# Twelve of sixteen batches of an expert layer combined inside the next stage

**Profile.** How to read it: one execution, slowest core, us unless ns; L and a number is a source line. 1 busy time by engine, 2 the same in 40 slices (tenths; PEclk the granted TensorE clock), 3 DMA queues, 4 the chain that set the end, 5 groups by cost and what they waited for, 6 DMA issues and landing times. The chain is left out here.

```text
span 3589.0 us, 74982 instructions
## 1 busy us (share of the span) xinstructions
PE 3165.8 (88%) x30324; PEld 2191.8 (61%) x30324; DVE 1804.1 (50%) x4518; ACT 1185.1 (33%) x2326; POOL 927.7 (26%) x771
## 2 busy tenths in 40 slices
PE   8886999999987878877777999779998899999989
PEld 3333555555666764655644555569997786566656
DVE  8887544543233463442386666543333663355543
ACT  1222323323223323221234556422222462144433
POOL 1000442442000000423426878611111210104001
PEclk9998999999989988988888999979999899999989
DMA  4223000000132020533601111068887200021100
GB/s 150 57 65 93 20 9 17 9 9 8 43 55 24 4 47 6 163 111 103 200 20 47 30 30 30 7 253 326 329 331 259 90 14 13 19 74 52 52 14 19
DMA packets 173982, 287.22 MB, mean 80 GB/s; under 512 B 79184, under 2 KB 144261, under 8 KB 164338
## 3 DMA queue, kind: packets, MB, share of 16 engines
q1 hardware_dynamic: 166194, 262.48, 23.5%
q0 software_dynamic: 7488, 20.46, 1.7%
HBM read 244.49 MB, written 28.48 MB: 76 GB/s over the span
## 5 line engine op out<-in xcount | busy, mean ns | idle before, releaser
L2646 PE MATMUL ps<-L_ffn_xsT,arena 128*128 128x128 f32 x2584 | 311.8, 280 | 20.2 <-DVE L_ffn_xsT L2445 16.1
L2646 PEld LDWEIGHTS ps<-L_ffn_xsT,arena 128*128 128x128 f32 x2584 | 303.6, 196 | 23.5 <-DVE L_ffn_xsT L2445 18.3
L161 POOL TENSOR_TENSOR rstd<-nsc,mhalf 112x4 f32<-112x4 f32 (+1 forms) x24 | 40.0, 1668 | 907.7 <-DVE nsc L154 906.7
L820 POOL TENSOR_TENSOR L_xattn_rn<-L_xattn_ss,mhalf 125x16 f32<-125x16 f32 (+1 forms) x64 | 185.6, 2901 | 258.6 <-DVE L_xattn_ss L883 258.6
L3329 POOL TENSOR_TENSOR L_xattn_pT<-L_xattn_pT,L_xattn_keep 125x678 int32<-125x678 int32 x128 | 190.2, 1507 | 71.5 <-ACT L_xattn_pT L3584 71.5
L2544 ACT ACTIVATE L_ffn_silu<-ps,arena 128x128 f32<-128x128 f32 x280 | 102.8, 367 | 269.0 <-PE ps L2646 253.7
L701 PE MATMUL ps<-L_attn_prod,arena 128*32 128x448 f32 (+28 forms) x672 | 158.9, 510 | 28.7 <-DVE L_attn_prod L510 28.4
L2454 DVE SCALAR_TENSOR_TENSOR L_ffn_hT<-ps,arena,L_ffn_silu 128x128 f32<-128x128 f32 x280 | 98.0, 351 | 155.5 <-ACT L_ffn_silu L2544 155.3
L2323 POOL DMA_INDIRECT L_ffn_rows_out<-L_ffn_ys,L_ffn_dest x78 | 79.5, 1020 | 339.6 <-DVE L_ffn_ys L2463 303.8
L997 PE MATMUL ps<-arena,L_xattn_cT 128*125 128x512 f32 x384 | 166.1, 592 | 0.0
L2659 PE MATMUL ps<-arena,L_ffn_hT 128*128 128x256 f32 x646 | 155.6, 385 | 0.1
(11 more groups left out here) (599 smaller groups left out, 6814.9 us busy)
## 6 DMA issues: line engine op xcount, KB each, us to landing
arena<-in_L_ffn_up SPq DMA_DIRECT2D x35, 2056.0 KB
arena<-in_L_ffn_down SPq DMA_DIRECT2D x35, 1152.0 KB
L_xattn_ctxT<-in_ctxT SPq DMA_DIRECT2D x48, 375.0 KB, 3.7
arena<-in_L_ffn_up SPq DMA_DIRECT2D x43, 384.0 KB
L_attn_a<-L_attn_skew SPq DMA_DIRECT2D x16, 784.0 KB, 5.1
L_xattn_ctx<-in_ctx SPq DMA_DIRECT2D x30, 375.0 KB
arena<-L_xattn_kp SPq DMA_DIRECT2D x64, 93.8 KB, 3.3
L_xattn_mask<-in_mask SPq DMA_DIRECT2D x32, 164.1 KB, 8.6
```

What stands on the lines that cost most here:

```text
L820: nc.gpsimd.tensor_tensor(rn[0:r, i], ss[0:r, i], core.mhalf[0:r, 0:H], ALU.pow).then_inc(po_r.step("root", i), 1)
L2646: ins = nc.tensor.matmul(ps[:, 2 + b % 4, half * TS:(half + 1) * TS], self.up(i % WU, k, half * HM + m), xsT[:, i % 2, k], start=(k == 0), ...
```

**Timings so far.**

| what | before |
|---|---|
| median of three executions | 3556.07 us (3554.3 to 3569.99) |
| profiled execution, its own time | 3591.05 us |
| span of the trace | 3589.0 us |
| PE (TensorE) busy | 3165.8 us, 88% |
| DVE (VectorE) busy | 1804.1 us, 50% |
| ACT (ScalarE) busy | 1185.1 us, 33% |
| POOL (GpSimd) busy | 927.7 us, 26% |
| 2780.00 to 2793.70: DVE busy, PE busy | 13.38 us, 0 us |

**Reference program.**

```python
def _L2_ffn_ref(x, router_w, router_b, w1, b1, w2, b2):
    logits = (x @ router_w.T + router_b) / TEMP
    topk_val, topk_idx = jax.lax.top_k(logits, K)
    weights = jax.nn.softmax(topk_val, axis=-1)
    xf = x.reshape(-1, d)
    outs = jax.vmap(_expert_ffn, in_axes=(None, 0, 0, 0, 0))(xf, w1, b1, w2, b2)
    outs = jnp.transpose(outs, (1, 0, 2))
    idx = topk_idx.reshape(-1, K)
    gathered = jnp.take_along_axis(outs, idx[:, :, None], axis=1)
    combined = (gathered * weights.reshape(-1, K, 1)).sum(axis=1)
    return combined.reshape(b, t, d)
...
x = x + _L2_ffn_ref(_layernorm(x, axis=-1), ...)
x = x + _L3_attn_ref(_layernorm(x, axis=-1), ...)
...
def _block(hs, ...):                      # in _L3_attn_ref
    h = _layernorm(hs, ln1_g, ln1_b)
    qkv = _student_linear(h, *ca)
    ...
    scores = jnp.where(causal, scores, jnp.asarray(-10000.0, scores.dtype))
    attn = jax.nn.softmax(scores, axis=-1)
    ...
    hs = hs + o
```

**Patch.** The third block's experts stage sets HERE = 1: it fetches and combines only the first group of four batches, works out its variances, and leaves both roots to the next stage; GpSimd's last work there is its last scatter. The other experts stage keeps HERE = NCH, and so all that it did. The shares move into a tile that outlives the stage (shares). The self-attention stage fetches groups 1 to 3 into y and a new tile (second) ahead of its prefetch, takes the two roots of the first four batches on GpSimd, combines batches 4 to 15 in pairs between its other VectorE work, and works out the variances and roots of batches 4 to 7 and 8 to 15 apart.

```diff
 class Experts:
+    HERE = NCH
...
-    def next_lead_pool(self, core):
-        pass
...
+        core.results = rows_out
...
-        s, e2, rden = sb("s", [T, K, NB]), sb("e2", [T, NB]), sb("rden", [T, NB])
+        s, e2, rden = core.shares, sb("e2", [T, NB]), sb("rden", [T, NB])
...
-            for g in range(NCH):
+            for g in range(self.HERE):
                 for k in range(K):
...
-            self.next_lead_pool(core)
-            norm_pool(core, lead, 0, U)
+            if self.HERE == NCH:
+                norm_pool(core, lead, 0, U)
...
-            for g in range(NCH):
+            for g in range(self.HERE):
                 if self.shared and g == NCH - 1:
...
 class L2Experts(Experts):
+    HERE = 1
...
-    def next_lead_pool(self, core):
-        twice_pool(core, self.twice, 0, U)
...
 class L3Self:
...
         @block.sync
         def _(sp):
+            for g in range(1, NCH):
+                for k in range(2):
+                    src = core.results[(k * NB + g * U) * T:(k * NB + (g + 1) * U) * T, :].rearrange("(u t) c -> t u c", t=T)
+                    to = second[:, (g - 1) * U:g * U, :] if k else core.y[0:T, g * U:(g + 1) * U, :]
+                    sp.dma_start(to, src).then_inc(fetched[g - 1], DMA)
             run.prefetch(sp)
...
+            for to, i in ((core.rstd2, 2), (core.rstd, 0)):
+                nc.gpsimd.tensor_tensor(to[:, 0:U], core.nsc[:, i, 0:U], core.mhalf[0:T, 0:U], ALU.pow).then_inc(root, 1)
             pool.wait_ge(ve_x.sem, ve_x.at(1, "h"))
...
             causal(0)
-            twice_pool(core, twice)
-            norm_pool(core, norm)
+            twice_pool(core, twice, U, 2 * U)
+            norm_pool(core, norm, U, 2 * U)
             for n in range(1, NB):
                 causal(n)
+                if n == U:
+                    twice_pool(core, twice2, 2 * U, NB)
+                    norm_pool(core, norm2, 2 * U, NB)
...
             def front(n):
                 if n == U:
                     dve.wait_ge(twice, 3)
+                if n == 2 * U:
+                    dve.wait_ge(twice2, 3)
...
+            def combined(c):
+                if c % 2 == 0:
+                    dve.wait_ge(fetched[c // 2], 2 * DMA)
+                for k in range(2):
+                    for u in range(2):
+                        n = U + 2 * c + u
+                        if k:
+                            dve.wait_ge(ve_c.sem, ve_c.at(c, "first", u))
+                        x = core.x[0:T, n, :]
+                        nc.vector.scalar_tensor_tensor(out=x, in0=second[:, n - U, :] if k else core.y[0:T, n, :], scalar=core.shares[:, k, n:n + 1], in1=x,
+                                                       op0=ALU.mult, op1=ALU.add).then_inc(ve_c.step("second" if k else "first", u), 1)
+                for u in range(2):
+                    dve.wait_ge(ve_c.sem, ve_c.at(c, "second", u))
+                    row_stats(core, dve, U + 2 * c + u).then_inc(ve_c.step("stats", u), 1)
+
+            dve.wait_ge(root, 1)
             front(0)
             front(1)
-            norm_vector(core, dve, norm)
-            twice_vector(core, dve, norm, twice)
+            combined(0)
             dve.wait_ge(run.arrived, run.loads)
             queries(0)
             front(2)
+            dve.wait_ge(root, 2)
             kept(0)
+            combined(1)
             shifted(0, 0)
             shifted(0, 1)
             queries(1)
             front(3)
+            dve.wait_ge(ve_c.sem, ve_c.at(1, "stats", 1))
+            norm_vector(core, dve, norm, U, 2 * U)
+            twice_vector(core, dve, norm, twice, U, 2 * U)
             dve.wait_ge(pe_b.sem, pe_b.at(0, "bias"))
             nc.vector.tensor_tensor(wo[0:1, 0, :], ps[0:1, 3, 0:D], self.bp.s0, ALU.add).then_inc(bias, 1)
             kept(1)
...
                 if i + 2 < NB:
                     kept(i + 2)
+                if i < U:
+                    combined(2 + i)
+                if i + 1 == U:
+                    dve.wait_ge(ve_c.sem, ve_c.at(1 + U, "stats", 1))
+                    norm_vector(core, dve, norm2, 2 * U, NB)
+                    twice_vector(core, dve, norm2, twice2, 2 * U, NB)
                 prepared(i)
                 if i >= 1:
                     divided(i - 1)
```

More of the change, by code:

```diff
@@ L68, in __init__ @@
         self.mhalf = sb("mhalf", [128, 16])
+        self.shares = sb("shares", [T, 2, NB])
         self.arena = [sb(f"arena{i}", [128, ARENA]) for i in range(2)]
@@ L4428, in build @@
         inverse, wide = sb("inverse", [T, 2, H]), sb("wide", [T, W])
+        second = sb("second", [T, NB - U, D])
+        fetched = [core.semaphore(f"fetched{g}") for g in range(1, NCH)]
+        norm2, twice2, root = (core.semaphore(t) for t in ("norm2", "twice2", "root"))
+        ve_c = Progress(core, "vector_combined", ("first", 2), ("second", 2), ("stats", 2))
         wqk = self.wide
@@ L4492, in kept @@
                     normed_rest(core, dve, norm)
+                if n == 2 * U:
+                    normed_rest(core, dve, norm2)
                 normed(core, core.y[0:T, n, :], n).then_inc(ve_y.step("y"), 1)
```

**Predicted.** VectorE was taken to bound the opening, then TensorE with VectorE close beside it. Gains of 12 and 0.5 us, less 0.5, 2 and 3.5, made 6.5 us gained: 3549.5 us, range 3540 to 3561.

**Effect.** The kernel needs nearly the same time, 0.38% less.

| what | before | after |
|---|---|---|
| median of 20 executions | 3562.3 us (3553.15 to 3576.49) | 3550.41 us (3539.44 to 3557.03) |
| ratio after / before | | 0.9962, 95% interval 0.9952 to 0.9972 |
| span of the trace | 3589.0 us | 3549.8 us |
| the stretch: start of the third block's last expert result to start of the last projection matmul of the self-attention | 222.6 us | 212.8 us |

A forecast was written before the change was run, and what follows sets the result against it.

The forecast's parts named there:

- a net 12 us at the opening (three groups, less one root): Self-attention opening: three later groups leave VectorE's path, 13.7 us; one GpSimd root of 1.22 us enters; net about 12 gained.
- a cost of 1.22 us: Self-attention opening: one root on GpSimd, now ahead of the first batch, adds 1.22 us to the path.
- 0.5 us from two transfers in the queue in place of eight: First fetch in the experts stage: may land 0.5 us sooner, with two transfers queued in place of eight.
- 0.5 us lost on the second group's fetch: Second group arrives near 2786, its first two batches end near 2788, against first queries near 2787.5: 0.5 us lost.
- the next two batches are free: Second group's next two batches: their combination falls into VectorE's 5.7 us wait for GpSimd and costs nothing.
- 2 us lost before the second scores: After the second group's batches: the statistics' arithmetic and the later roots hold up the second scores by 2 us.
- 3 to 4 us lost in the loop: Self-attention loop: four further pairs on VectorE, partly covered by its waits, cost 3 to 4 us in all.
- 2.3 us less the slack in each of four rounds: Loop: each pair costs VectorE 2.3 us, against 0.60 us before the division and about 1 us until TensorE's second turns.

**Why the prediction came out as it did.**

The prediction gave 3549.5 us, in a range of 3540 to 3561, with a gain of 6.5 us, and gave 0.91 to a time within 0.5% of before. Measured were 3550.41 us and a gain of 13.5 us (10.0 to 17.1). The time was met, and the change stayed within 0.5% (0.38%); the forecast gain was half of the measured one. The forecast started from 3556.07, the median of three executions of before; twenty gave 3562.3. That cancels most of what was missed in the gain: that the forecast time lies only 0.9 us from the measured one is luck.

**The main cause.** The time comes from the stage change, and two parts of the change make it together: twelve batches are combined, 13.5 us of VectorE's work, behind TensorE's work and in VectorE's own waits instead of ahead of them; and GpSimd's two roots of the first four batches move into the next stage, so that the end of GpSimd's work no longer holds up the stage change. From the first combination to the next stage's first normalised batch it was 19.5 us before and is 7.7 after; with the later losses, the stretch from the last expert result to the last projection went from 222.6 to 212.8 us. With the twelve batches combined in one stretch ahead of that first batch, and all else as changed, the stretch took 229.4 us and the kernel's ratio was 1.0001: no gain left; 5.9 us of that stretch are VectorE's wait for the transfers, which are issued later. With the roots put back into the experts stage, and all else as changed, the stretch took 219.5 us: 3.1 of the 9.8 us left (one execution).

**Step: a net 12 us at the opening (three groups, less one root).** Right: 11.83 us. But the price of the alternative was not seen. The prediction took the move of the first roots for a cost of 1.22 us. It is what makes the gain possible: with the two roots of the first four batches back on GpSimd at the end of the experts stage, 6.0 us passed between its last root and the stage change, and the first batch came 13.95 us after the first combination in place of 7.66. In the kernel before, such 6 us would lie hidden: the roots ended at 2782.40 and VectorE combined until about 2793.4. In the changed kernel GpSimd's last work of the stage is its last scatter (2736.64), long before VectorE is done at 2750.3.

**Step: 0.5 us from two transfers in the queue in place of eight.** Right: from the last expert result to the first combination 8.63 us, against 9.30; in seven traces with two transfers queued it was 8.5 to 8.8, in three with eight 9.1 to 9.6.

**Step: 0.5 us lost on the second group's fetch.** Not lost. From the issue of the group's first transfer (2750.59) to its use (2756.01) it was 5.4 us, where 6.0 were forecast, and the first queries came 6.03 us after the first batch, against 5.97. That the next two batches are free was right too: VectorE's wait ahead of its first maximum is 2.81 us now, 5.71 before.

**Step: 2 us lost before the second scores.** This is the term that was sized worst. The arithmetic of the variances is there (1.1 us on VectorE, 2769.68 to 2770.81) and holds up the second scores, but by 0.7 us: they begin 9.81 us after the first scores, where it was 9.08. And even that does not show in the sum, since the first scores came 0.6 us sooner after the first batch (9.14 us, against 9.76): TensorE's first product took 5.75 us, against 6.36, with a granted clock that rose from 0.50 (1.2 GHz) to 1.00 (2.4 GHz) sooner. The net loss is 0.1 us (18.95 us from the first batch to the second scores, against 18.84). That the clock paid was not forecast. It is no single trace's luck: the product took 5.75 to 6.16 us in the seven traces of kernels that combine only four batches ahead of the stage change, and 6.33 to 6.65 in the three that combine all sixteen. The shorter idling of TensorE ahead of it (16.9 us, against 29.4) is not the reason: with the twelve batches combined in one stretch after the stage change it had idled 34.2 us, and the product took 5.86. The reason stays open.

**Step: 3 to 4 us lost in the loop.** 2.5 us, right in kind: TensorE's second half of turns waits for the division behind pair, variances and scaling. But not 2.3 us less the slack in each of four rounds: the first two lost nothing (the gain stays at 11.7 us up to the scores of batch 4), since VectorE combines while it would otherwise wait for TensorE or for GpSimd's mask. The third lost 0.2 us, the fourth, which also has the variances of eight batches, 1.65, and the one behind it 0.6. Two attempts to take this away made it worse. With VectorE's division put ahead of the pair, the roots and so a mask came late, TensorE's clock fell to 0.50 in the wait, and the stretch took 217.1 us. With GpSimd's roots of the last eight batches left out, the mask ran beside VectorE's scaling, which took 3.20 us in place of 1.66, and the stretch took 216.7.

**What is open.** The ratio says 13.5 us (10.0 to 17.1), the stretch 9.8, which lies at the lower edge of that interval. Hints say that the rest is real: the kernel before with the two tiles only reserved took 0.9985 (0.9975 to 0.9995), while the kernel before, run against itself, took 1.000 (0.9985 to 1.0016); the change with all tiles outside the self-attention stage at their old places took 0.9968, the change beside it on the same chip 0.9951. But these intervals overlap, and the changed kernel with the division put ahead of the pair, which has the new places too, gained 5.7 us by its ratio (0.9984) and 5.5 by its stretch: no rest there. No trace shows a stage that is faster with the new places: the second trace of the kernel before is as fast up to the last expert result (2727.9 us) as those with the new ones (2725.1 to 2742.5), though it traced the fastest of twelve executions. Neither a cause nor the existence of the rest is shown.

**What to carry to other kernels.**

Work that one engine does alone at the end of a stage costs all its time. The same work in the next stage's opening was free here where it fell behind TensorE's first product or into VectorE's own waits, so look for these waits before splitting anything else. Look at which engine closes the stage, too: where GpSimd's roots closed the experts stage, 6 us passed after the last of them, so they had to move. And in a loop in which every engine's order is fixed, a moved piece has more than one deadline: before moving it off one wait, list what else stands behind it on each engine.

**What the runs showed of the hardware.**

**6 us without a row passed between GpSimd's last root and a stage change.** This is the changed kernel with the first two roots put back at the end of the experts stage, where GpSimd has issued indirect transfers before; there is one trace of it. GpSimd's last root ended at 2747.61, and no engine had a row, and no data moved, until the stages changed at about 2753.6. At the end of the third block's graph attention, where GpSimd issues no indirect transfers, its last root ended at 1893.41 and VectorE opened the next stage at 1895.12, 0.33 us behind its own last work. From the timeline of the kernel before:

```profile
1892.40 1.01 POOL L161 TENSOR_TENSOR rstd<-nsc,mhalf 112x4 f32<-112x4 f32 x1
...
1895.12 0.73 DVE L197 TENSOR_SCALAR L_xattn_xn<-x,mean,rstd 112x256 f32<-112x256 f32 x2 [0.33 <-PEq L5138]
```

Whether the 6 us are the closing of the transfers or something else that GpSimd does without a row, no run here separates; that the indirect transfers have to do with it is argued from the difference of the two stages alone. The Trainium skill (GPSIMD Engine Reference, 2.1 Instruction dispatch) knows a time of that size: the first call to a freshly loaded function of GpSimd additionally pays about 6 us, measured as 5.95, with no instruction visible in the profile. No run here shows that this is what happened.

**GpSimd's mask and VectorE's scaling held each other up.** In the kernel without GpSimd's roots of the last eight batches, the mask meets three scalings. The large one took its usual 1.28 us; the two small ones behind it, which take 0.47 us together in the changed kernel, took about 1 us each. Rows of two narrow windows of that kernel's timeline, VectorE's and then GpSimd's:

```profile
2804.44 0.95 DVE L4347 TENSOR_SCALAR arena<-arena 128x8 f32<-128x8 f32 x1
...
2805.31 1.14 DVE L4347 TENSOR_SCALAR arena<-arena 1x256 f32<-1x256 f32 x1
...
2805.33 0.98 POOL L4473 TENSOR_SCALAR_AFFINE_SELECT L_attn_p<-L_attn_p 112x896 f32<-112x896 f32 x1
```

The first half of the mask ran from 2804.36, the second from 2805.33, 0.98 us each: each small scaling lasted until the half mask that it met had ended. (The second scaling's row begins 0.02 us ahead of its half mask's, too close to tell the order from the rows.) The other way round it shows too: in the kernel with the division put ahead of the pair, a large scaling ran from 2801.53 for 1.40 us, and the half mask that begins at 2801.80 took 1.97 us in place of 0.98. The Trainium skill (SBUF — State Buffer, Who interferes with whom) has the rule: a tensor_scalar of VectorE can enter a mode that takes the port pair it shares with GpSimd, and whoever issues first holds the pair for the whole instruction, while the other fully blocks. By that rule, the trace agrees, to within 0.15 us.

**TensorE's granted clock fell in the middle of a full loop**, from 1.00 to 0.50. Without the roots of the last eight batches TensorE stood for 2.98 us, and the eight matmuls of the projection behind took 3.62 us in place of 1.89. With the division put ahead of the pair it stood for 1.59 and then 1.88 us, with 0.60 us of work between, and the scores behind took 1.85 us in place of 1.05. A single gap of 1.45 us, in the changed kernel, left the clock at 1.00: the matmuls of the projection behind it took the same 1.89 us as before. So a wait of TensorE there can cost more than its own length.
